# A weight stage reordered: the first six weight pieces turned by PE, three sets of gate/up banks

## The edit

- The first six weight pieces are loaded into slots of their own without waiting for one another, and PE turns them as f32 by an identity matrix into the two `proj_ps` banks. ACT makes both the doubled sizes (Abs, scale 2) and the bf16 copy out of these banks. The other 18 pieces are loaded and cast by ACT and turned by DMA as before.
- The loads of token tiles 2 and 3 and of token block 1 are issued by ACT between the first pieces; the SiLU table is loaded at the start.
- While the eight early tiles run, every third pair uses the two `proj_ps` banks for gate and up and a buffer of its own for SiLU, so three pairs are in flight and not two; the first two projections wait until all early pairs are consumed.
- Another order: tiles of block 1 are normalised in steps 4, 4, 5, 6 (before: 4 to 7) and turned ahead of pieces 9, 9, 10, 11 (before: behind pieces 9 to 12); another count of pairs per step; SiLU and product run one pair, the square two pairs behind PE; the first hidden tile is normalised in steps 21 and 22 (before: 20 to 23).
- Loads of the attention weights' units move from the sync engine's queue to ACT's.

```diff
 GU_PIECES, PIECES = 16, 24
+PE_TURNED = 6
 UNITS = 16
...
+def bank_free(j):
...
+    return j if j < 4 * EARLY else j + 1
...
-def pairs_until(k):
-    return min(4 * EARLY, int(1.55 * (k + 1) + 1.1)) if k >= 0 else 0
...
-def step_pairs(p):
-    return range(pairs_until(p - 5), pairs_until(p - 4)) if p >= 4 else range(0)
+def pairs_until(p):
+    return 2 * max(p - 3, 0) if p < 8 else min(4 * EARLY, 8 + (3 * (p - 7) + 1) // 2)
...
+NORM_STEP = (4, 4, 5, 6)
+TURN_X1 = (9, 9, 10, 11)
...
+def norms(p):
+    return [t for t in range(TILES) if NORM_STEP[t] == p]
...
+def step_pairs(p, behind=0):
+    first, last = (max(0, pairs_until(k) - behind) for k in (p - 1, p))
+    return [divmod(j, EARLY) for j in range(first, last if p < PIECES - 1 else 4 * EARLY)]
...
+        def bank(ps, j):
+            if j < 4 * EARLY and j % 3 == 2:
+                return proj_ps[:, 0 if ps is gate_ps else 1, :]
+            return ps[:, (j % 3 if j < 4 * EARLY else j) % 2, :]
...
+        def silu_rows(j):
+            if j < 4 * EARLY and j % 3 == 2:
+                return o_buf[:, 1, :]
+            return silu[:, (j % 3 if j < 4 * EARLY else j) % 2, :]
...
-        w_raw = (aw_raw[:, :, :].rearrange("p s d -> p (s d)"), att_w[:, 12288:14336].bitcast(F32))
+        def w_raw(p):
+            if p < PE_TURNED:
+                return slot(5 + p // 2)[:, PIECE * (p % 2):PIECE * (p % 2 + 1)]
+            return att_w[:, 12288:14336].bitcast(F32) if p % 2 else aw_raw[:, :, :].rearrange("p s d -> p (s d)")
...
+        ident = slot(4)[:, PIECE:PIECE + P]
         w_row = (aw_hl[:, :, :].rearrange("p r n -> p (r n)").bitcast(BF16), bias[:, :].bitcast(BF16))
...
             def turn_piece(p):
-                sp.wait_ge(wb_done, p + 1)
-                if p >= 5:
-                    sp.wait_ge(wq_done, p - 4)
+                sp.wait_ge(wb_done, p - PE_TURNED + 1)
+                sp.wait_ge(wq_done, p - 4)
                 sp.dma_start_transpose(w_turn[p % 5].rearrange("p (a m) -> p a m", a=8), w_row[p % 2])\
...
+            for t in range(2):
+                sp.dma_start(x_tile(0, t), x_v[0][:, t]).then_inc(x0_here[t], 16)
             for t in range(TILES):
-                sp.dma_start(x_tile(0, t), x_v[0][:, t]).then_inc(x0_here[t], 16)
-            for p in range(PIECES):
+                turn_x(0, t)
+            for p in range(PE_TURNED, PIECES):
+                for t in range(TILES):
+                    if TURN_X1[t] == p:
+                        turn_x(1, t)
                 turn_piece(p)
-                if p in (1, 2):
-                    turn_x(0, 2 * p - 2)
-                    turn_x(0, 2 * p - 1)
-                if p == 3:
-                    load_x(1)
                 if p == 13:
                     load_x(2)
-                if 9 <= p < 9 + TILES:
-                    turn_x(1, p - 9)
-            load_unit(0)
-            load_unit(1)
             turn_h(0)
...
                 if p < PIECES:
-                    if p >= 2:
-                        act.wait_ge(wb_done, p - 1)
+                    if p >= PE_TURNED + 2:
+                        act.wait_ge(wb_done, p - PE_TURNED - 1)
+                    dst, here = w_raw(p), first_here[p] if p < PE_TURNED else raw_here[p % 2]
                     if p < GU_PIECES:
-                        src = gu_v[:, :, p, :]
-                        dst = w_raw[p % 2].rearrange("p (s d) -> p s d", s=2)
+                        src, dst = gu_v[:, :, p, :], dst.rearrange("p (s d) -> p s d", s=2)
                     else:
                         src = down_v[(p - GU_PIECES) // 2][:, PIECE * (p % 2):PIECE * (p % 2 + 1)]
-                        dst = w_raw[p % 2]
-                    nc.scalar.dma_start(dst, src).then_inc(raw_here[p % 2], 16)
+                    nc.scalar.dma_start(dst, src).then_inc(here, 16)
...
+            def first_sizes(p):
+                for s in range(2):
+                    act.wait_ge(turned_done, 2 * p + s + 1)
+                    if p >= 4:
+                        act.wait_ge(what_done, p - 3)
+                    last = nc.scalar.activation(w_twice[p % 4][:, 512 * s:512 * s + 512], proj_ps[:, s, :], ACT.Abs,
+                                                scale=2.0)
+                last.then_inc(w2_done, 1)
...
+            def first_bf16(p):
+                if p >= 5:
+                    act.wait_ge(wq_done, p - 4)
+                for s in range(2):
+                    nc.scalar.activation(w_turn[p % 5][:, 512 * s:512 * s + 512], proj_ps[:, s, :], ACT.Copy)\
+                      .then_inc(evicted, 1)
...
                 if p < PIECES:
-                    act.wait_ge(raw_here[p % 2], 16 * (p // 2 + 1))
-                    if p >= 2:
-                        act.wait_ge(wt_here[(p - 2) % 5], 16 * ((p - 2) // 5 + 1))
-                    nc.scalar.activation(w_row[p % 2], w_raw[p % 2], ACT.Copy).then_inc(wb_done, 1)
+                    act.wait_ge(raw_here[p % 2], 16 * ((p - PE_TURNED) // 2 + 1))
+                    if p >= PE_TURNED + 2:
+                        act.wait_ge(wt_here[(p - 2) % 5], 16 * ((p - 2 - PE_TURNED) // 5 + 1))
+                    nc.scalar.activation(w_row[p % 2], w_raw(p), ACT.Copy).then_inc(wb_done, 1)
...
             def twice_size(p):
-                if p < PIECES:
-                    act.wait_ge(wt_here[p % 5], 16 * (p // 5 + 1))
-                    if p >= 4:
-                        act.wait_ge(what_done, p - 3)
+                if p < PE_TURNED:
+                    first_sizes(p)
+                    first_bf16(p)
+                elif p < PIECES:
+                    act.wait_ge(wt_here[p % 5], 16 * ((p - PE_TURNED) // 5 + 1))
+                    act.wait_ge(what_done, p - 3)
                     nc.scalar.activation(w_twice[p % 4], w_turn[p % 5], ACT.Abs, scale=2.0).then_inc(w2_done, 1)
...
+            act.wait_ge(consts, 1)
+            nc.scalar.activation(y_scale[:, :], neg_half[:, :], ACT.Silu)
             load_piece(0)
-            load_piece(1)
-            to_bf16(0)
+            for t in (2, 3):
+                nc.scalar.dma_start(x_tile(0, t), x_v[0][:, t]).then_inc(x0_here[t], 16)
+            for p in range(1, 4):
+                load_piece(p)
+            nc.scalar.dma_start(xs[:, TILES * D:2 * TILES * D].rearrange("p (t d) -> p t d", t=TILES),
+                                x_v[1]).then_inc(x_here[1], 16)
+            for p in range(4, PE_TURNED + 2):
+                load_piece(p)
             x_high(0, 0)
-            load_piece(2)
-            to_bf16(1)
-            twice_size(0)
-            load_piece(3)
             x_high(0, 1)
+            first_sizes(0)
+            first_bf16(0)
             x_high(0, 2)
+            x_high(0, 3)
             group_means(0)
-            to_bf16(2)
-            twice_size(1)
-            load_piece(4)
-            x_high(0, 3)
+            first_sizes(1)
+            first_bf16(1)
             group_means(1)
-            to_bf16(3)
-            twice_size(2)
-            load_piece(5)
-            to_bf16(4)
+            first_sizes(2)
+            first_bf16(2)
             for p in range(PIECES):
-                js = [divmod(j, EARLY) for j in step_pairs(p)]
-                if js:
-                    silu_gate(js[0][1], js[0][0])
+                made = step_pairs(p, 1)
+                for q, i in made[:1]:
+                    if p > 4:
+                        silu_gate(i, q)
                 group_means(p + 2)
+                for q, i in made[1:2]:
+                    silu_gate(i, q)
+                if p == 3:
+                    silu_gate(0, 0)
                 twice_size(p + 3)
-                if len(js) > 1:
-                    silu_gate(js[1][1], js[1][0])
-                if js:
-                    square(js[0][1], js[0][0])
-                if 4 <= p < 4 + TILES:
-                    x_high(1, p - 4)
-                if p >= 20:
-                    h_high(0, p - 20)
-                to_bf16(p + 5)
-                if len(js) > 1:
-                    square(js[1][1], js[1][0])
-                load_piece(p + 6)
+                for q, i in made[2:]:
+                    silu_gate(i, q)
+                for t in norms(p):
+                    x_high(1, t)
+                for q, i in step_pairs(p, 2):
+                    square(i, q)
+                if p in (21, 22):
+                    h_high(0, 2 * p - 42)
+                    h_high(0, 2 * p - 41)
+                if p + 5 >= PE_TURNED:
+                    to_bf16(p + 5)
+                    load_piece(p + 7)
+            act.wait_ge(wb_done, PIECES - PE_TURNED)
+            for u in range(2):
+                nc.scalar.dma_start(aw_raw[:, u, :], qkv_v[u]).then_inc(aw_here[u], 16)
             for i in range(1, EARLY):
...
             for p in range(PIECES):
-                js = [divmod(j, EARLY) for j in step_pairs(p)]
-                norm = p - 4 if 4 <= p < 4 + TILES else None
-                if norm is not None:
-                    ln_stats(1, norm)
```

(93 more changed lines are left out.)

## What the kernel has to compute

```python
def layernorm(x):
    return (x - mean(x)) / sqrt(var(x) + 1e-5)

def ternary_quant(w, g=64):              # per group of 64 along a row, in bf16
    w = w.astype(bfloat16); w_g = w.reshape(-1, g)
    scale = clip(mean(abs(w_g), -1, keepdims=True), 1e-8, None)
    q = clip(round(w_g / scale), -1, 1)
    return w + ((q * scale).reshape(w.shape) - w)

def ffn(x, w_gate_up, w_proj):           # w_gate_up (4096, 512), w_proj (512, 2048)
    gate, up = split(x @ ternary_quant(w_gate_up).T, 2)
    h = silu(gate) * up
    return rms_norm(h) @ ternary_quant(w_proj).T

def attn(x, w_qkv, w_proj, b_proj):      # 16 heads of 32, per batch row
    q, k, v = x @ w_qkv.T; q, k = relu(q), relu(k)
    vk = [v; 1] @ k.T                    # per head, over the tokens
    out = vk @ q
    return (out[:-1] / (out[-1] + 1e-15)) @ w_proj.T + b_proj

# x: (4, 512, 512) f32
x = x + 0.5 * ffn(layernorm(x))
x = x + attn(layernorm(x))
x = x + 0.5 * ffn(layernorm(x))
```

## Where the time went without the edit

| | before |
|---|---|
| median of 3 runs | 949.63 us (948.3 to 951.16) |
| profiled execution, its own time | 948.29 us |
| span of the profile | 946.5 us |
| mean granted clock of TensorE | 0.984 |
| PE busy | 879.5 us (93%) |
| DVE busy | 479.0 us (51%) |
| ACT busy | 391.4 us (41%) |
| chain that ended last | PE 83%, DMA 6%, DVE 5%, ACT 3% |

### Its profile

The page is one execution under the profiler, slowest core; times in us unless marked ns, Lnnn a source line. Parts: engine busy times, 40 slices in busy tenths (PEclk is TensorE's granted clock), DMA queues, the critical chain, the costliest instruction groups (busy, mean ns, idle before and its releaser), DMA issues.

```text
span 946.5 us, 11456 instructions
## 1 busy us (share of the span) xinstructions
PE 879.5 (93%) x4175; PEld 416.8 (44%) x4240; DVE 479.0 (51%) x978; ACT 391.4 (41%) x738; POOL 58.6 (6%) x86
## 2 busy tenths in 40 slices
PE   1486999799799999999999999999999999999998
PEld 0332444344344444445455555544444444444443
DVE  6685777874433535453537463654444443343332
ACT  6665776543653435421212121334444433343341
POOL 1010000010000000010000000000010000000000
PEclk9888999899899999999999999999999999999999
DMA  9954552299562767852232323205334344432326
GB/s 243 212 134 123 137 130 67 56 194 171 139 139 25 136 132 163 154 98 55 45 46 45 45 45 45 45 12 111 68 67 68 67 89 94 85 68 56 56 56 134
DMA packets 257721, 91.21 MB, mean 96 GB/s; under 512 B 244224, under 2 KB 244224, under 8 KB 257664
## 3 DMA queue, kind: packets, MB, share of 16 engines
q1 hardware_dynamic: 252160, 77.88, 42.4%
q10 hardware_dynamic: 5504, 12.58, 4.4%
HBM read 25.43 MB, written 4.19 MB: 31 GB/s over the span
## 4 chain that ended last, share of the span: by engine, by line
PE 83%; DMA 6%; DVE 5%; ACT 3%; issue 1%; SPq 1%; POOL 0%; ACTq 0%; DVEq 0%
PE gate_ps L986 22%; PE up_ps L986 20%; PE proj_ps L998 20%; PE up_ps L1073 7%; PE gate_ps L1073 7%; PE proj_ps L1008 4%; DVE slots L725 2%; PE proj_ps L1084 2%; DMA att_w<-bias 1%; DMA att_w<-in_L_ffn_w_gate_up_dram 1%; DMA slots<-slots 1%; DMA aw_raw<-in_L_ffn_w_gate_up_dram 1%; ACT slots L516 1%; PE sum_ps L974 1%; PE gate_ps L1023 1%
## 5 line engine op out<-in xcount | busy, mean ns | idle before, releaser
L986 PE MATMUL gate_ps<-gu_w,xT 128*128 128x512 bf16 (+1 forms) x925 | 214.6, 373 | 7.2 <-ACT silu L495 6.2
L986 PE MATMUL up_ps<-gu_w,xT 128*128 128x512 bf16 (+1 forms) x927 | 212.0, 369 | 1.1 <-issue 0.2
L998 PE MATMUL proj_ps<-down_w,slots 128*128 128x512 bf16 x940 | 209.9, 379 | 1.9 <-DMA slots<-slots 0.8
L712 DVE SCALAR_TENSOR_TENSOR slots<-up_ps,silu 128x512 f32<-128x512 f32 x128 | 88.4, 691 | 214.8 <-PE up_ps L986 180.2
L495 ACT ACTIVATE silu<-gate_ps 128x512 f32<-128x512 f32 x128 | 75.8, 592 | 205.0 <-PE gate_ps L986 205.0
L998 PEld LDWEIGHTS proj_ps<-down_w,slots 128*128 128x128 f16 x960 | 93.9, 98 | 113.9 <-issue 1.3
L986 PEld LDWEIGHTS gate_ps<-gu_w,xT 128*128 128x128 f16 x944 | 91.5, 99 | 113.3 <-issue 10.5
L986 PEld LDWEIGHTS up_ps<-gu_w,xT 128*128 128x128 f16 x944 | 90.6, 98 | 104.6 <-issue 1.4
L505 ACT ACTIVATE o_buf<-slots 128x512 f32<-128x512 f32 x128 | 80.4, 628 | 99.8 <-DVE slots L712 99.8
L725 DVE SCALAR_TENSOR_TENSOR slots<-slots,inv 128x512 f16<-128x512 f32 x124 | 90.9, 744 | 8.5 <-ACT slots L516 8.5
L516 ACT ACTIVATE slots<-slots,inv 128x512 f16<-128x512 f32 x124 | 86.3, 711 | 19.1 <-POOL inv L454 19.1
(11 more groups left out here) (87 smaller groups left out, 710.3 us busy)
## 6 DMA issues: line engine op xcount, KB each, us to landing
aw_raw<-in_L_attn_w_qkv_dram SPq DMA_DIRECT2D x24, 256.0 KB, 3.0
aw_raw<-in_L_ffn_w_gate_up_dram ACTq DMA_DIRECT2D x8, 512.0 KB, 4.3
att_w<-in_L_ffn_w_gate_up_dram ACTq DMA_DIRECT2D x8, 512.0 KB, 4.1
out_dram<-xs SPq DMA_DIRECT2D x16, 256.0 KB, 2.4
xs<-in_L_attn_x_dram SPq DMA_DIRECT2D x3, 1024.0 KB, 6.4
aw_raw<-in_L_ffn_w_proj_dram ACTq DMA_DIRECT2D x4, 512.0 KB, 3.5
att_w<-in_L_ffn_w_proj_dram ACTq DMA_DIRECT2D x4, 512.0 KB, 3.5
aw_raw<-in_L_attn_w_proj_dram SPq DMA_DIRECT2D x8, 256.0 KB, 3.1
```

What stands on the lines that cost most here:

```text
L712: nc.vector.scalar_tensor_tensor(out=h_rows(i, q), in0=up_ps[:, j % 2, :], scalar=GU_OUT, in1=silu[:, j % 2, :], op0=ALU.mult, op1=ALU.mul ...
L986: mm = nc.tensor.matmul(ps[:, j % 2, first:first + width], xT(m)[:, t, r, k, :], gu_w[:, k, c:c + width], start=(k + r == 0), stop=(k == D ...
L998: mm = nc.tensor.matmul(proj_ps[:, use % 2, :], h_turned(i)[:, r, j, :], down_w[:, j, :], start=(r + j == 0), stop=(r == 1 and j == HC - 1))
```

## Measured

New time over old: 0.9578, so faster.

The median is 909.93 us (908.84 to 911.68, four runs) against 950.39 us before (four runs, the three of the table above among them): a ratio of 0.9578, with a 95% interval of 0.9552 to 0.9603, or 40.5 us less. The profiled execution took 911.68 us with a span of 909.9 us; before it was 948.29 and 946.5. So the two traces account for 36.6 us: the one of before happens to be the fastest of its runs and the one of after the slowest.

The account below looks back on a forecast made before the run. The prediction took the kernel as PE-bound, but with PE held up from 24 to 96 us by weight pieces and block 1's turning. Gains of 14 + 1 + 3 = 18 us took 949.6 to 932 us, range 921 to 944.

Parts of the forecast that it names:

- PE is not yet the bound: From 24 to 96 us: late weight pieces and block 1's turning hold PE; some 14 of 23.7 us idle come back.
- The six loads at once and the PE turns: Early weight pieces: six turns leave the DMA queue, added PE turns fall where PE is idle; within the 14 us.
- From 96 us on the pace stays, since PE already does 93% there: Stretch from 96 us on: PE, busy 22.25 of 24 us at full clock, keeps its pace.
- a third set of banks: Stretch from 96 us on: another set of banks can recover perhaps 1 us.
- At the end 3 us: PE's 5.68 us wait for the first hidden tile: turned a step earlier, but projections wait for the last pair; 3 us.
- All at the front: The whole 18 us gain lies at the front of a PE-bound kernel, so that it reaches the end.
- The way to the other side: First eight steps: ACT becomes the bound, stalls DVE's chain about 3 us a step; 6 us lost, 956 us; slower 0.08.

## Afterwards

### Why the prediction was wrong

The forecast was 932 us, with 921 to 944 us as the range; the kernel takes 909.9 us in place of 950.4. The way was right, and the size was less than half: 18 us were summed, and the two traces differ by 36.6 us (the medians by 40.5). **The main cause is order: PE no longer stands behind work that other queues and engines had been told to do first.** Its idle time went, not its work: the waits of PE that the profile names fell from 60.6 to 22.2 us, and PE busy rose from 93 to 97% of the span. Three stretches hold 28 of the 36.6 us between the traces, and each of them grows again when one order alone is put back into the changed kernel: from the third to the ninth pair (14.8 us gained; with block 1's old order 17.9 lost), from the ninth pair to the last (4.6; with the lag of SiLU and product taken out 8.6 lost) and from the ninth tile to the end (8.6; with the attention weights' loads back on the sync engine's queue 7.1 lost). By terms, the sum had 14 us up to the ninth pair, 1 us for the stretch behind it, 3 us at the end of the stage and nothing later; the traces have 19.8, 4.6, 3.6 and 8.6.

- *"PE is not yet the bound" up to 96 us, held by pieces that arrive one by one and by the turning of block 1.* Right, and the size was too small: from the start to the ninth pair 19.8 us were gained where the sum had 14. By stretches the second is the larger: 5.0 us up to the third pair, 14.8 from there to the ninth. Moving block 1's normalisation and turns forward in the kernel before, and nothing else, took off 13.4 us; putting them back in the changed kernel cost 16.7 us. The forecast took DVE, at 18.8 of 24 us, as what keeps the early steps long. DVE just filled up: from 24 to 72 us it worked 40.3 us in place of 34.5.
- *The six loads at once and the PE turns.* With them the third pair starts 5.0 us earlier, no more. But they belong together: with the six loads kept and the turns by DMA, ACT stood idle for 8.5 us ahead of the first turned piece, and the kernel took 921.4 us. The turns fall where PE has time, as forecast: the 8 of a piece take 1.04 to 1.94 us, and behind the last of them PE still waits 6.4 us for sizes ahead of the third pair.
- *"From 96 us on the pace stays, since PE already does 93% there"; a third set of banks perhaps 1 us.* This step failed. The missing 7% was a wait of the group sums for the sizes that ACT makes, 4.3 us in five waits between the ninth pair and the last, and ACT made them late because it first waited for the pair that PE was at. With SiLU and product one pair behind PE that stretch fell from 93.2 to 88.65 us, and PE is 100% busy. With the lag taken out of the changed kernel it took 927.2 us, 17.3 more, and the stretch 97.3 us. With two sets of banks and the lag it took 910.6 us: beside the lag the third set brings nothing. The lag's price is larger than what the stretch gained, because without it PE also waits for a turned tile and for weights that DVE has not finished. The prices of the parts taken out one by one (7.6, 16.7, 11.5, 17.3 us) add up to 53 us, more than the whole; they overlap and are no shares of it.
- *At the end 3 us, since the turned first hidden tile comes earlier but the projections wait for the last pair.* The size was right: PE's wait ahead of the first projection fell from 5.68 to 2.11 us, 3.6 us. What is left is another wait than the one named: the last weights, which DVE finishes. The earlier tile wasn't tried by itself.
- *"All at the front".* This step failed too, and with 8.6 us it is the largest single term that the sum lacked. The move of the attention weights' loads for the row sums from the sync engine's queue to ACT's was in the diff and was not priced. These loads stood behind turns of hidden tiles that they have nothing to do with; ACT waited 13.6 us for one, and PE stood still for 6.17 us behind that. Behind the ninth tile 8.6 us were gained, and with only these loads put back the kernel took 917.5 us, 7.6 more.
- *The way to the other side, ACT as the bound at 956 us.* It didn't come: ACT's busy time rose to 20.45 of 24 us at most, ahead of the third pair PE's waits fell from 32.6 to 18.7 us, and from the ninth pair to the last PE waits for nothing.

By the Trainium skill ("DMA: Bandwidth & Descriptors", "Issuing engines are not separate DMA queues"), starting transfers from several engines "will only save the time on the sequencer it takes to initiate the DMA", which it calls small as a rule beside the transfer. The trace agrees that the transfer is no faster: a load of 256 KB takes 3.1 us from issue to landing on the sync engine's queue and 3.0 us on ACT's. What the move saved here is something else: the load's issue came 10.2 us after ACT had begun to wait, because four turns stood ahead of it in the program.

What stays open: whether the new count of pairs per step has a part in the 4.6 us of the steady stretch, what PE turns would bring with loads that go out two at a time, what two sets of banks would do without the lag, and what the three orders together would bring in the kernel before, with no PE turns. None of these was tried; of the three orders only block 1's was tried alone there (13.4 us).

### What to carry to other kernels

Before an engine at 93% is called full, ask what ends its last waits: if it is an engine that itself waits for the full one, let that engine's consumer work lag by one tile, and check if more buffers are needed at all. Read a queue's program as a path: a small load behind turns that wait for other engines starts as late as they do, 10.2 us here, and what counts is whether one long wait comes of it or many short ones. And price every part of a diff, also the ones outside the stage that the change is about.

### What the runs showed of the hardware

A wait of PE can cost more than its length. In the kernel before, 6.68 and 6.17 us of idle time were each followed by 8 matmuls of 512 columns in 3.59 and 3.57 us in place of 1.89, and the granted clock of the stretch from 72 to 96 us was 0.86: the first matmuls ran at 1.2 GHz and not 2.4. A wait of 1.12 us that ended at 68.23 us was followed by 8 in 1.90 us, at the full clock. With block 1's order put back, waits of 3.54 and 7.74 us had slow matmuls behind them. There the waits add up to 12.4 us and the matmuls behind them cost 5.5 us more than at full speed, together nearly all of the 18.0 us by which the ninth pair starts later in that trace (83.81 us in place of 65.79). The Trainium skill ("TensorE: Matmul & The Clock Gate", Part 1) gives 426.7 and 215.7 ns from start to start of such matmuls at the two clocks. The traces agree: 3.38 us from the start of eight to the start of the next eight behind the wait of 7.74 us (423 ns each), and 1.73 us at full clock (216 ns).

PE turned eight 128 x 128 blocks of f32 in 1.91 to 1.94 us early on and in 1.04 us later, so six pieces took 9.8 us of PE time in all. Beside the slow turns eight matmuls of 128 columns took 1.06 us, beside the fast ones 0.61, which is how the two clock levels are told apart here: the view gives a granted clock of 1.00 for the first 24 us all the same.

A DMA turn of a 256 KB piece took 9.9 us from its issue to the start of its reader where eight loads of 512 KB, four token tiles and the four of block 1 had been issued ahead of it, and 3.3 us in the kernel before, where loads went out two at a time.
